# Attention of a hybrid block on one core: stacked query halves, the maximum carried in a contracted row, f32 probabilities

### What does this kernel compute?

```python
c_q = x @ Wq_down                                    # 512 -> 64
c_kv = x @ Wkv_down
q_c = (c_q @ Wq_up).reshape(b, s, N_HEADS, HEAD_DIM)   # 128 heads x 4
q_r = (x @ Wq_rope).reshape(b, s, N_HEADS, ROPE)       # 128 heads x 64
k_c = (c_kv @ Wk_up).reshape(b, s, N_HEADS, HEAD_DIM)
v_c = (c_kv @ Wv_up).reshape(b, s, N_HEADS, HEAD_DIM)
k_r = x @ Wk_rope
scores = (jnp.einsum('bqhd,bkhd->bhqk', q_c, k_c) + jnp.einsum('bqhd,bkd->bhqk', q_r, k_r)) / scale
attn = jax.nn.softmax(scores, axis=-1)
out = jnp.einsum('bhqk,bkhd->bqhd', attn, v_c)
out = out.reshape(b, s, N_HEADS * HEAD_DIM)
return out @ Wo
```

### Which lines change?

The queries and keys of a pair lie in 128 contracted rows instead of separate 128-row tiles for each part. The high part of a head's queries takes 64 rows and the low part the other 64, against keys that hold the same high part in both halves (`key_a` by `q_a`). A second matmul takes the high queries against the low keys in 64 rows, and in the other 64 rows the content queries and keys (12 rows, three cut passes of 4) and one row that holds the negative maximum against a constant (`key_b` by `q_b`). So a unit's scores are two passes and the broadcast matmuls are gone. The maximum gets to its row by another way: 8 columns of maxima of a half pair are turned by one small matmul, ScalarE copies them to f16, and two DMAs place them. The content product into latent space is gone; three small loads per pair or half pair bring content rows instead. The probabilities stay f32: no f16 copy, no subtraction, and the values are applied by f32 matmuls. Projections run three half pairs ahead, maxima two, and the cut of the rope weights comes after the first exponent of a pair.

The stage in front of the pairs makes content keys too, in place of the turned key weights. In the diff below the PE part is kept whole as far as it acts on a pair; of the others the new functions.

```diff
@@ the tensors @@
-    key = [[sb(f"key{e}{p}", [P, TOK], F16) for p in "hl"] for e in range(2)]
-    vals = sb("vals", [P, TT, P, 10], F16)
+    key_a = sb("key_hi", [P, TOK], F16)
+    key_b = sb("key_low", [P, 2, 2, TOK], F16)
+    key_m = sb("key_max", [P, 2, 2, TOK], F16)
+    q_a = sb("q_parts", [P, 2, 2, TOK], F16)
+    q_b = sb("q_mixed", [P, 2, 2, TOK], F16)
+    vals = sb("vals", [P, TT, P, 5])
...
-        probs = [sb2(f"probs{u}", [P, 512]) for u in range(2)]
-        probs_p = [[sb2(f"probs_{p}{u}", [P, 2, 256], F16) for p in "hl"] for u in range(8)]
+        probs = [sb2(f"probs{u}", [P, 512]) for u in range(8)]
@@ the sync engine @@
+                def load_q(pr, k, h):
+                    sp.wait_ge(st_ready, pr * 8 + 4 * h - 12 + LEAD)
+                    alone(sp, m.held)
                     for e in range(2):
+                        sp.dma_start(q_b[content_rows(e), k, e, h * HALF:(h + 1) * HALF],
+                                     qc_rows[ds(pr * 24 + 12 * e, 12), h * HALF:(h + 1) * HALF]
+                                     ).then_inc(qc_landed[k][h], 16)
...
+                def place_rows(pr, k, h):
+                    sp.wait_ge(row_taken, pr * 2 + h + 1 + LEAD)
+                    alone(sp, m.held)
+                    for e in range(2):
+                        sp.dma_start(q_b[max_row(e), k, e, h * HALF:(h + 1) * HALF], rows_k[k][h][4 * e:4 * e + 4, :]
+                                     ).then_inc(row_landed[k][h], 16)
+
+                def step(pr, k, near, far, behind):
+                    for h in range(2):
+                        if (near, far)[h]:
+                            load_q(*ahead(pr, k, h, 3))
+                        if h == 0 and far:
+                            load_km(pr + 2, k)
+                        if h == 0 and near:
+                            load_kb(pr + 1, 1 - k)
+                        if h == 0 or near:
+                            place_rows(*ahead(pr, k, h, 1))
+                        if h == 1 and far:
+                            load_rope_later(pr, k)
@@ TensorE @@
-                    nc.tensor.matmul(m.bank[1][:, :], wk_k[k][:, :], content_k[k][:, cols], start=True, stop=True
-                                     ).then_inc(proj_done, 1)
...
                     for t in range(2):
                         last = nc.tensor.matmul(s_bank[u % 2][:, t * 256:(t + 1) * 256],
-                                                q[k][e][0][:, at + t * P:at + (t + 1) * P],
-                                                key[e][0][:, at:at + 256], start=True, stop=True)
+                                                q_b[:, k, e, at + t * P:at + (t + 1) * P],
+                                                key_m[:, k, e, at:at + 256], start=True, stop=True)
...
+                def turn_max(pr, k, h, turned):
+                    pe.wait_ge(max_done, pr * 8 + 4 * h + 4 + LEAD)
+                    pe.wait_ge(t_out, turned + LEAD)
+                    pe.wait_ge(row_taken, pr * 2 + h + LEAD)
+                    nc.tensor.matmul(t_bank[0:8, 0:P], neg_max[h][:, :], m.identb[:, :], start=True, stop=True
+                                     ).then_inc(row_ready, 1)
...
                     for t in range(2):
                         ks = slice(at + t * P, at + (t + 1) * P)
-                        for i, (a, r) in enumerate(split_passes(key[e][0][:, ks], key[e][1][:, ks],
-                                                                q[k][e][0][:, at:at + 256],
-                                                                q[k][e][1][:, at:at + 256])):
-                            nc.tensor.matmul(st_bank[u % 2][:, t * 256:(t + 1) * 256], a, r,
-                                             start=t == 0 and i == 0, stop=False, skip_group_check=True)
-                    pe.wait_ge(max_done, pr * 8 + u + 1 + CREDIT)
-                    bank = st_bank[u % 2][:, :].rearrange("p (t q) -> p t q", t=2)
-                    for t in range(2):
-                        last = nc.tensor.matmul(bank[:, :, t * P:(t + 1) * P],
-                                                neg_max[u % 4][:, t:t + 1].to_broadcast([P, P]),
-                                                m.identb[:, :].unsqueeze(1).to_broadcast([P, 2, P]),
-                                                start=False, stop=t == 1, skip_group_check=True)
+                        to = st_bank[u % 2][:, t * 256:(t + 1) * 256]
+                        nc.tensor.matmul(to, key_a[:, ks], q_a[:, k, e, at:at + 256], start=True, stop=False)
+                        last = nc.tensor.matmul(to, key_b[:, k, e, ks], q_b[:, k, e, at:at + 256],
+                                                start=False, stop=True)
                     last.then_inc(st_ready, 1)
...
                     for kt in range(2):
-                        for part in range(2):
-                            for j in range(4):
-                                e, b = j // 2, j % 2
-                                rows = 10 - 5 * part
-                                last = nc.tensor.matmul(
-                                    ot_bank[32 * j:32 * j + rows, h * 256:(h + 1) * 256],
-                                    vals_k[k][:, 4 * h + 2 * b + kt, e, 0:rows],
-                                    probs_p[4 * h + j][part][:, kt, :],
-                                    start=kt == 0 and part == 0, stop=kt == 1 and part == 1,
-                                    skip_group_check=True)
+                        for j in range(4):
+                            e, b = j // 2, j % 2
+                            last = nc.tensor.matmul(
+                                ot_bank[32 * j:32 * j + 5, h * 256:(h + 1) * 256],
+                                vals_k[k][:, 4 * h + 2 * b + kt, e, :],
+                                probs[4 * h + j][:, kt * 256:(kt + 1) * 256],
+                                start=kt == 0, stop=kt == 1, skip_group_check=True)
                     last.then_inc(vals_done, 1)
...
+                def step(pr, k, near, far, behind):
+                    for h in range(2):
+                        more, next_max = (near, far)[h], near
+                        p3, p2 = ahead(pr, k, h, 3), ahead(pr, k, h, 2)
+                        if more:
+                            project(*p3, (0, 1))
+                        scores(pr, k, h, 0)
+                        if next_max:
+                            scores_for_max(*p2, 0)
+                        if more:
+                            project(*p3, (2,))
+                        scores(pr, k, h, 1)
+                        if next_max:
+                            scores_for_max(*p2, 1)
+                        if h == 0 or near:
+                            turn_max(*ahead(pr, k, h, 1), pr - 1 if behind else 0)
+                        if more:
+                            project(*p3, (3,))
+                        scores(pr, k, h, 2)
+                        if next_max:
+                            scores_for_max(*p2, 2)
+                        if h == 1 and behind:
+                            turn_back(pr - 1)
+                        scores(pr, k, h, 3)
+                        if next_max:
+                            scores_for_max(*p2, 3)
+                        if h == 1:
+                            values(pr, k, 0)
+                        elif behind:
                             values(pr - 1, 1 - k, 1)
@@ ScalarE @@
+                def exponent(pr, h, u):
+                    act.wait_ge(st_ready, pr * 8 + 4 * h + u + 1 + LEAD)
+                    if u == 0:
+                        act.wait_ge(vals_done, pr * 2 + h - 1 + LEAD)
+                    nc.scalar.activation(probs[4 * h + u][:, :], st_bank[u % 2][:, :], ACT.Exp, scale=EXP_SCALE
+                                         ).then_inc(exp_done, 1)
...
+                def step(pr, k, near, far, behind):
+                    for h in range(2):
+                        more, p3 = (near, far)[h], ahead(pr, k, h, 3)
+                        exponent(pr, h, 0)
+                        if h == 0 and far:
+                            cut_rope(pr + 2, k)
+                        if h == 1 and behind:
                             take_outputs(pr - 1)
+                        exponent(pr, h, 1)
+                        if h == 0 or near:
+                            take_max(*ahead(pr, k, h, 1))
+                        if more:
+                            queries(*p3, 0)
+                        exponent(pr, h, 2)
+                        if more:
+                            queries(*p3, 1)
+                        exponent(pr, h, 3)
+                        if h == 1 and behind:
                             take_turned(pr - 1)
@@ VectorE @@
+                    dve.wait_ge(q_hi, pr * 4 + 2 * h + e + 1)
+                    nc.vector.tensor_copy(q_b[main_rows(e), k, e, cols], q_a[main_rows(e), k, e, cols]
+                                          ).then_inc(q_dup, 1)
```

(163 more changed lines are left out.)

304 lines of the change are left out of this document (136 added, 168 removed).

### What does the profiler show before the change?

One profiled execution on the slowest core, in us unless ns is written; L12 is line 12 of the kernel. 1 busy time (PEld: TensorE's weight loads), 2 busy tenths in 40 slices (PEclk: granted clock), 3 DMA queues, 4 the chain that ended last, 5 costly groups with the idle time before them and its releaser, 6 DMA issues. The chain is left out here.

```text
span 2959.2 us, 62427 instructions
## 1 busy us (share of the span) xinstructions
PE 2702.3 (91%) x19416; PEld 1638.3 (55%) x19416; DVE 1905.9 (64%) x2668; ACT 2064.8 (70%) x3865; POOL 1594.6 (54%) x1587
## 2 busy tenths in 40 slices
PE   5899999999999998828999999999999999999977
PEld 3466666666666665414555545555455455554543
DVE  3567677767677775536756757657577476674754
ACT  2599999999999997126856848748477486583851
POOL 2266666666666665103836818548277284581861
PEclk7799999999999999859999999999999999999988
DMA  3100000000000000023422313313134132141311
GB/s 79 61 18 21 17 21 17 21 17 17 21 17 21 17 21 16 19 24 111 156 72 99 127 40 144 115 66 125 71 102 153 34 137 99 67 156 39 132 47 43
DMA packets 165117, 190.93 MB, mean 65 GB/s; under 512 B 57232, under 2 KB 122768, under 8 KB 156880
## 3 DMA queue, kind: packets, MB, share of 16 engines
q1 hardware_dynamic: 165072, 190.37, 19.4%
HBM read 183.05 MB, written 7.27 MB: 64 GB/s over the span
## 5 line engine op out<-in xcount | busy, mean ns | idle before, releaser
L668 POOL TENSOR_TENSOR probs_l<-probs,probs_h 128x512 f16<-128x512 f32 x512 | 592.9, 1159 | 426.4 <-ACT probs_h L828 426.4
L1407 DVE SCALAR_TENSOR_TENSOR conv<-bank,chan,conv 128x510 f32<-128x510 f32 (+2 forms) x480 | 351.3, 745 | 259.4 <-ACT conv L1252 230.7
L869 DVE TENSOR_REDUCE neg_max<-bank 128x2 bf16<-128x512 f32 x512 | 339.8, 683 | 218.4 <-PE bank L707 214.5
L1095 PE MATMUL bank<-xT_hi,w_in_h 128*128 128x512 f16 x1152 | 437.9, 380 | 38.6 <-DVE conv L1407 38.6
L1095 PE MATMUL bank<-xT_lo,w_in_h 128*128 128x512 f16 x1152 | 437.2, 380 | 0.0
L1095 PE MATMUL bank<-xT_hi,w_in_l 128*128 128x512 f16 x1152 | 437.1, 379 | 0.0
L828 ACT ACTIVATE probs_h<-probs 128x512 f16<-128x512 f32 x512 | 322.4, 630 | 25.9
L1553 POOL TENSOR_TENSOR acum_slot<-acum_slot,cb_diag 128x512 f32<-128x512 f32 x256 | 320.8, 1276 | 5.3 <-ACT acum_slot L1278 3.4
L1278 ACT ACTIVATE acum_slot<-acum_slot,steps_slot 128x128 f32<-128x128 f32 x1024 | 306.1, 387 | 20.3 <-DVE acum_slot L1435 19.7
L823 ACT ACTIVATE probs<-bank 128x512 f32<-128x512 f32 x512 | 300.3, 586 | 5.1 <-POOL probs_l L668 1.1
L1537 POOL COPY steps_slot<-steps 128x40 f32 (+1 forms) x64 | 13.9, 218 | 493.0 <-DVE xdec L1417 399.1
(11 more groups left out here) (257 smaller groups left out, 6222.7 us busy)
## 6 DMA issues: line engine op xcount, KB each, us to landing
acum_slot<-acum_rows SPq DMA_DIRECT2D x64, 1024.0 KB, 4.6
in_raw<-_L_attn_b_in_proj_w_dram SPq DMA_DIRECT2D x128, 256.0 KB, 5.6
grow_slot<-grow_rows SPq DMA_DIRECT2D x64, 512.0 KB, 5.9
rope_raw<-in_L_attn_a_Wq_rope_dram SPq DMA_DIRECT2D x64, 256.0 KB, 2.8
out_raw<-L_attn_b_out_proj_w_dram SPq DMA_DIRECT2D x64, 256.0 KB, 4.6
in_raw_first<-_L_attn_b_in_proj_w_dram SPq DMA_DIRECT2D x16, 256.0 KB, 5.7
content_slot<-qc_rows SPq DMA_DIRECT2D x64, 48.0 KB
x_resid<-in_L_attn_a_x_dram SPq DMA_DIRECT2D x1, 2048.0 KB, 10.4
```

Source lines behind the costliest of these rows:

```text
L668: nc.gpsimd.tensor_tensor(probs_p[u][1][:, :, :].rearrange("p t q -> p (t q)"), probs[u % 2][:, :], probs_p[u][0][:, :, :].rearrange("p t ...
L869: nc.vector.tensor_reduce(neg_max[u % 4][:, :], s_bank[u % 2][:, :] .rearrange("p (t k) -> p t k", t=2), AX.X, ALU.max, negate=True).then_ ...
L1095: last = nc.tensor.matmul(b_proj[h][:, :], x, w, start=i == 0, stop=i == len(passes) - 1)
L1407: nc.vector.scalar_tensor_tensor(acc[:, :, back:], src[:, :, 0:256 - back], chan[:, ds(t0, 1), 3 - back], acc[:, :, back:], ALU.mult, ALU. ...
```

### What were the times without the change?

| what | value |
|---|---|
| time, median of 3 runs | 2963.08 us (2961.89 to 2963.66) |
| profiled execution | 2961.79 us, span 2959.2 us |
| TensorE busy | 2702.3 us, 91% of the span |
| VectorE / ScalarE / GpSimd busy | 1905.9 / 2064.8 / 1594.6 us |
| ScalarE, exponent of a unit (L823) and its f16 copy (L828) | 586 ns and 630 ns, 512 of each |
| GpSimd, low part of the probabilities (L668) | 1159 ns, 512 |
| VectorE, maxima of a unit (L869) | 683 ns, 512 |
| load of a pair's rope weights, issue to landing | 256 KB, 2.8 us |
| TensorE busy in the window 108 to 1154 us (the pairs) | 1021.42 of 1046.00 us, granted clock 1.00 |

### Did it help?

Faster: a run takes 7.2% less time than it did.

The changed kernel takes 2748.73 us (median of 4 runs, 2747.34 to 2750.07), against 2963.09 us for the kernel before in the same comparison. The ratio is 0.9277, with a 95% interval of 0.9261 to 0.9293. The time lies in the range of the prediction, near its low end: 214 us were gained where 175 were forecast.

A forecast was written before the change was run, and what follows sets the result against it. TensorE was taken to bound the 64 pairs: 2.9 us less a pair saves 184 us, about 8 us are added for the stage in front and further fill, giving 2788 us, range 2745 to 2860 us.

The forecast's parts named there:

- TensorE's list for a pair: In the 64 attention pairs: TensorE's work bounds them and shrinks by a net 2.9 us a pair, 184 us in all.
- the small turn of the maxima: In each pair on TensorE: two small turns of the maxima add about 0.2 us.
- the forecast's own terms: TensorE per pair: scores 1.76 us less, broadcasts 1.76 less, content 0.43 less; values 1.76 instead of 0.88; turns add 0.2.
- The values in f32: Value matmuls of a pair: column groups still overlap in f32, so four groups cost 1.76 us instead of 0.88.
- The strongest other side: Value matmuls run one after another: 7 us a pair instead of 1.76, kernel about 3120 us; no chance of its own.
- the work taken off ScalarE and GpSimd: In the pairs: ScalarE's 5 us and GpSimd's 9.3 us a pair are off the path, so removing them gains nothing.
- The waits allowed for the maximum's new way: Turn, copy and two DMAs in the pairs: want 3 to 4 of about 4 us; a few tenths a pair allowed.
- The stage in front was forecast 8 us longer: Before the pairs: fewer projection passes, eight more f32 matmuls, more stores and a further fill ahead add about 8 us.
- the forecast of 13.4 us a pair: In the attention: a pair falls from 16.3 to 13.4 us, with TensorE still the bound.

### Why was the prediction right, and where its terms were off?

**The main cause is TensorE's list for a pair, which the change made shorter.** TensorE bounds the pairs before and after. Of the 213 us between the two profiled executions about 162 us are the shorter list. A further 35 us are waits of TensorE between the pairs' first and last turn of outputs, and 17 us came ahead of the first turn, 13.5 of them before the first projection. With 32 matmuls of 256 columns put back into each pair, as many as the change took from scores and broadcasts, the changed kernel took 2970.2 us against 2963.7 for the kernel before, although ScalarE and GpSimd stayed relieved.

**The list was judged right in kind and 22 us too large in size.** The forecast was 2.9 us a pair, 184 us. With the f16 copy and the subtraction left out, the kernel before takes 15.84 us a pair and the changed one 13.28. In a window of 400 us in the middle TensorE has no recorded idle time in either, so the list is worth the difference, 2.56 us a pair, 162 us in 63 pairs. The term that was mis-sized is the small turn of the maxima: 0.2 us for two was allowed, and one alone holds TensorE for 0.25 us. With 0.5 us the forecast's own terms (scores, broadcasts, content products, values, turns) give 1.76 + 1.76 + 0.43 - 0.88 - 0.5 = 2.57 us.

**The values in f32 were sized right.** The forecast put them at 4 x 0.44 us a pair because matmuls in separate column groups overlap in f32 too, 0.88 us more than in f16. The trace after shows 0.98 us for a half pair with its gaps, and 0.54 us before (600.95 to 601.49 us), so 0.88 us more a pair. With values and probabilities in one f16 pass the kernel took 2665.4 us, 83 us less, where 82 were expected. The strongest other side, four heads one after another at 18.7 us a pair, did not come. The Trainium skill's "TensorE: Matmul & The Clock Gate" says in "Part 3: Packing small matmuls — row/col tiling" that matmuls at separate tile positions run at the same time. By that statement the trace agrees, for f32 in four column groups of 5 outputs.

**That the work taken off ScalarE and GpSimd, 5 and 9.3 us a pair, is off the path was the step that failed in part.** The kernel before, with the f16 copy and the subtraction left out and TensorE's list unchanged, took 2922.3 us, 41 us less, 35 of them between the first and last turn of outputs. About once a pair TensorE had been waiting for the exponent to free its bank of scores. The profile calls 7.6 us in 400 idle, and the prediction added nothing for them. Real pauses are longer than the recorded ones: at 602.21 us a pause of 0.50 us by the starts is written as 0.32. By the run without them these waits cost 0.56 us a pair, where the recorded idle time is 0.31. The trace points to ScalarE: between two exponents it had the f16 copy (0.63 us) and two copies of queries (1.21 us), while the exponents waited for GpSimd only four times, 1.1 us in all. No run took the work off one engine alone. The changed kernel also runs its projections and maxima further ahead, so that the lighter load is what ended the waits there is not shown; it is shown that the lighter load is enough. The Trainium skill's "Perfetto Trace Analysis", in "Identifying the Most-Contended Engine", warns that matmul busy time is no good measure of nearness to the peak, because pipelined instructions look smaller in the trace. The trace agrees with the warning and not with that reason: a record of 0.27 us stands for a step of 0.11, so 98% busy hid 0.56 us in 16.4.

**The waits allowed for the maximum's new way did not come.** The forecast allowed the turn, the copy and the two DMAs a few tenths of a us a pair in words; its sum (184 - 8 = 176 us) holds nothing for them. The trace shows the DMAs issued 2.5 us before the scores that need them, and TensorE without an idle time between 400 and 800 us.

**The stage in front was forecast 8 us longer and became 13.5 us shorter.** It did get eight more f32 matmuls. But 24 of its 72 f16 projection passes went, about 5.2 us at 0.215 us each, the pause before the content matmuls fell from 2.13 to 0.78 us, and TensorE ran the f32 matmuls at twice the clock. Against this the wait before the first projection grew from 3.3 to 7.3 us. In the kernel before the granted clock fell from 1.00 to 0.50 (2.4 to 1.2 GHz) soon after a pause of 2.13 us and stayed there from 66 us to the first projection at 95 us, so that 16 f32 matmuls of 512 columns took 27.5 us (64.4 to 91.9). In the changed kernel 24 such matmuls took 17.6 us (56.8 to 74.4) at 1.00, which is 9.9 us less. The form of the matmuls and the pause both matter. With a pause of 2.25 us put into the changed kernel, where matmuls alternate between two groups of 64 rows, the clock stayed up and the time was 2748.8 us. With the same pause and all matmuls of one row group before those of the other (a thin stretch, in the following) the clock fell for 10 us and the kernel took 2761.2 us. By an estimate only 3 to 5 of these 12.4 us are the low clock, and the rest is the lost overlap of the row groups and the later stores. And with the pause of the kernel before cut to 0.68 us the clock stayed up through its content matmuls, and that kernel took 14.8 us less, 2948.1; there it fell later, in thin value matmuls with waits of 0.89 and 0.75 us. The value matmuls of the changed kernel, thin too but without a pause, ran 7.31 us at 1.00. So in these runs each drop in a row of f32 matmuls came with a pause and a thin stretch together, and neither alone brought it. How long the pause must be stays open, since 0.68 us did not do it in one place and 0.89 and 0.75 us did in another. Why the clock came back after 10 us in one such stretch and not in 25 us of the other stays open.

The sum of the errors: 22 us too much for the list, 35 us too little for waits, about 25 us too little for what lies ahead of the first turn. Together 38 us, nearly the whole distance from 2788 to 2749. That the forecast of 13.4 us a pair came so close to the 13.28 measured is in part luck: the errors in the list and in the waits have opposite signs.

### What carries over to other kernels?

When one engine is full, write out its list for one turn of the loop and price each entry by the distance between starts, including small entries that interrupt a row of large ones; what other engines shed is then worth only the waits that they caused. To find these waits, compare starts with the step of an undisturbed row, since the recorded idle time is short by the tail of a pipelined matmul. In a stage of few matmuls look at the granted clock before pricing anything: there a shorter pause ahead of f32 matmuls in one row group, 0.68 us for 2.13, took 14.8 us off, while the stage with eight more f32 matmuls became shorter at the full clock.

### What did the runs show of the hardware?

- f32 matmuls in four column groups overlap: 8 of 256 columns by 5 outputs took 0.98 us with their gaps, where 8 in a row would take about 3.5 us by the 0.45 us for 256 columns of another stage, and f16 ones in the same places took 0.33 us.
- A matmul of 8 weight columns and 128 moving ones between larger ones held TensorE for 0.25 us with the gap before it, more than one of 256 columns (0.11 us).
- The granted clock stood at 0.50 over a stretch in which TensorE was recorded as busy all the time (4.00 of 4.00 us, f32 matmuls on 64 rows after a pause of 2.13 us), and at 1.00 over the same matmuls after a pause of 0.68 us.
